# VectorE's order within a step of a dense stage: selection behind the block's addition, bias product ahead of it

## The edit

In each step `add_y(g, -1)`, the addition of the bias product in step 1, moves ahead of the window's addition (`finish_step`), and the preparation of the next block (`begin_block`: next index, column base, selection) moves ahead of the gates, the additions of `y` and the normalizations. At the last step of a group the order stays as it was.

```diff
                     for e in range(E0):
                         rest_of_h(g, e, 0)
+                        if e == 1:
+                            add_y(g, -1)
                         finish_step(e, begin, middle, end)
+                        if e + 1 < E0:
+                            at_step(e + 1, begin, end, begin_block)
                         if e == 0:
                             gates(g)
                             if not first:
                                 add_y(g - 1, E0 - 1)
                         else:
-                            if e == 1:
-                                add_y(g, -1)
                             add_y(g, e - 1)
                         if not first and e in (1, 2):
                             norm_last(g - 1, e - 1)
                         if e == E0 - 2 and not final:
                             norm_first(g + 1, 1)
-                        if e + 1 < E0:
-
-                            at_step(e + 1, begin, end, begin_block)
-                        elif not final:
+                        if e == E0 - 1 and not final:
                             rest_of_x(g + 1)
 
                             pick_first(g + 1)
```

## What the kernel has to compute

```python
x = x + _L0_gnn_ref(_layernorm(x), ...)      # kept rows gathered by src, summed by dst, over degree
x = x + _L0_ffn_ref(_layernorm(x)[None], ...)[0]

def _L0_ffn_ref(x, Wr, br, W1, ..., Wo, bo):  # 8 experts, D = H = 256
    w = softmax(mean(x, 0) @ Wr + br)
    h = relu(bn(einsum('bfd,edh->bfeh', x, W1) + b1))
    h = relu(bn(einsum('bfeh,ehk->bfek', h, W2) + b2))
    y = einsum('bfeh,ehd->bfed', h, Wo) + bo
    return einsum('bfed,fe->bfd', y, w)
```

## The kernel as it stood

| | |
|---|---|
| median of 3 runs | 6004.15 us |
| profiled execution, its own time | 5995.64 us |
| its span | 5994.0 us |
| mean granted TensorE clock | 0.872 |
| busy: TensorE / VectorE / ScalarE / GpSimd | 4703.6 / 3193.2 / 2015.3 / 3911.7 us |
| expert layers in the stage | 800 + 800 activations on ScalarE |

### Its profile

How to read it: one execution, slowest core, us unless ns; L and a number is a source line. 1 busy time by engine, 2 the same in 40 slices (tenths; PEclk the granted TensorE clock), 3 DMA queues, 4 the chain that set the end, 5 groups by cost and what they waited for, 6 DMA issues and landing times. The chain is left out here.

```text
span 5994.0 us, 113639 instructions
## 1 busy us (share of the span) xinstructions
PE 4703.6 (78%) x24380; PEld 3868.8 (65%) x24381; DVE 3193.2 (53%) x8738; ACT 2015.3 (34%) x3545; POOL 3911.7 (65%) x4124
## 2 busy tenths in 40 slices
PE   7755899999999999999756666666666666749998
PEld 3324788888888888888644444444444444649998
DVE  8873566666666666666523333333333232547665
ACT  4431345455555554555400000000000000536665
POOL 5566766766666666766077777777777776264554
PEclk8776899999999999999977878888888788559999
DMA  5557777887878878787155555555555555872211
GB/s 172 169 165 205 230 229 232 236 233 225 234 229 234 235 225 234 231 237 214 62 156 154 151 157 158 156 147 159 158 159 158 145 158 148 252 208 88 73 56 39
DMA packets 474391, 1065.32 MB, mean 178 GB/s; under 512 B 94949, under 2 KB 258702, under 8 KB 471032
## 3 DMA queue, kind: packets, MB, share of 16 engines
q0 software_dynamic: 235392, 695.75, 40.9%
q1 hardware_dynamic: 219257, 311.99, 17.0%
q10 hardware_dynamic: 19508, 55.45, 2.9%
HBM read 852.31 MB, written 212.77 MB: 178 GB/s over the span
## 5 line engine op out<-in xcount | busy, mean ns | idle before, releaser
L713 POOL DMA_INDIRECT b_rows<-kept_rows,b_index x1664 | 1659.5, 997 | 741.0 <-issue 453.3
L1490 POOL DMA_INDIRECT c_rows<-x_normed,c_index x1664 | 1578.9, 949 | 659.4 <-issue 471.5
L1517 PE MATMUL c_sum_ps<-c_rows,c_sel 128*128 128x256 f32 x3328 | 1110.3, 498 | 769.2 <-DMA c_rows<-x_normed,c_index 555.1
L1517 PEld LDWEIGHTS c_sum_ps<-c_rows,c_sel 128*128 128x128 f32 x3328 | 799.7, 250 | 1084.5 <-issue 472.3
L1153 ACT ACTIVATE b_h_part<-b_h_ps,b_shift,b_g 128x500 fp32r<-128x500 f32 x800 | 613.5, 767 | 881.6 <-PE b_h_ps L1012 881.6
L1319 DVE TENSOR_TENSOR b_h_part<-b_h_full,b_h_part 128x500 fp32r<-128x500 f32 x800 | 521.0, 678 | 346.0 <-ACT b_h_full L1153 256.0
L1044 PE MATMUL b_y_ps<-first_of_Wo,b_h_part 128*128 128x256 f32 x3200 | 630.0, 290 | 46.2 <-DVE b_acc L1309 34.7
L1594 DVE TENSOR_TENSOR c_win<-c_sum_ps,c_so_far 128x256 f32<-128x256 f32 x208 | 88.2, 424 | 1080.3 <-PE c_sum_ps L1517 979.1
L1562 ACT ACTIVATE c_sums_columns<-c_t_ps 128x500 f32<-128x500 f32 x50 | 27.4, 586 | 1885.3 <-PE c_t_ps L1527 1885.3
L1153 ACT ACTIVATE b_h_full<-b_h_ps,b_shift,b_g 128x500 f32<-128x500 f32 x800 | 612.8, 766 | 35.5 <-PE b_mix_ps L1063 35.5
L737 PE MATMUL b_sum_ps<-b_rows,b_sel 128*128 x1664 | 461.6, 310 | 193.7 <-DVE b_sel L782 100.6
(11 more groups left out here) (257 smaller groups left out, 8004.3 us busy)
## 6 DMA issues: line engine op xcount, KB each, us to landing
b_so_far<-sum SPq DMA_DIRECT2D x208, 128.5 KB
sum<-b_win SPq DMA_DIRECT2D x208, 128.5 KB
b_rows<-kept_rows,b_index POOLq DMA_INDIRECT x1664
c_rows<-x_normed,c_index POOLq DMA_INDIRECT x1664, 2.8
c_so_far<-sum SPq DMA_DIRECT2D x208, 128.0 KB, 2.3
sum<-c_win SPq DMA_DIRECT2D x208, 128.0 KB
kept_rows<-a_kept_parts SPq DMA_DIRECT2D x25, 896.0 KB
expert_rows<-c_zeros ACTq DMA_DIRECT2D x32, 520.0 KB
```

Source lines behind the costliest of these rows:

```text
L713: nc.gpsimd.indirect_dma_start(out=rows[:, r % 2, j, 0:2 * D].bitcast(F32), out_offset=None, in_=table, in_offset=bass.IndirectOffsetOnAxi ...
L1490: nc.gpsimd.indirect_dma_start(out=rows[:, r, j, :], out_offset=None, in_=M["xl"], in_offset=bass.IndirectOffsetOnAxis(ap=index[:, r, j:j ...
L1517: nc.tensor.matmul(sum_ps[:, r % 2, 0:D], sel[:, r % 2, j, :], rows[:, r, j, :], start=j == 0, stop=j == CH - 1).then_inc(rows_used, 1)
```

## Expected

The prediction took TensorE to bound the dense stage. Its terms, -34 us (bias addition), -10 us (selection) and +6 us (gather), summed to -38 us, from 6004 to 5966 us, range 5945 to 5988 us.

## Timing with the edit

Change in run time: +0.36%.

The kernel after takes 6020.9 us (median of 15 runs, 6011.53 to 6030.44) against 6004.15 us before (15 runs, 5984.56 to 6011.24): the ratio is 1.0036, 95% interval 1.0027 to 1.0046. It was forecast faster, at 5966 us, and is slower. The kernel before was measured again beside each later set of kernels, at medians of 6002.7, 5998.3 and 6002.0 us, so a difference between kernels of different sets is good to some 5 us.

The account below looks back on a forecast made before the run.

Parts of the forecast that it names:

- TensorE bounds the stage and only its idle time can be won or added: Dense stage, 1000 to 2400 us: TensorE busy 1319 of 1400 us, so only some of 81 idle us can return.
- The bias addition ahead of the window's addition returns nearly all of the 34.7 us: Once per group, TensorE's 25 waits for the bias product's addition, 34.7 us, nearly all vanish: 34 us saved.
- The selection 1.7 to 1.9 us earlier returns another 10 us: Next block's selection passes four additions at 478 ns; of 54.4 us in 39 TensorE waits, 10 us are saved.
- the 54.4 us: TensorE's 39 waits for a selection between 480 and 2950 us in the kernel before, as the prediction read them.
- blocks done one behind another: Blocks ahead of the first group and in the catch-up, order unchanged: said to hold a large part of 54.4 us.
- the additions of y: On VectorE they move 2.3 us later behind the selection; TensorE needs them only a step later, so no cost.
- The gather takes back 6 us: TensorE waits 82.3 us for rows; GpSimd waits 141.2 us for buffer release and follows an earlier one; 6 us charged.
- The strongest way to the other side: y's additions hold up the next product, 6020 us: y's additions, 2.3 us later, cost 0.3 us in 175 steps, adding 15 us: 6020 us; chance of slower 0.04.

## Afterwards

### Why the prediction was wrong

**The main cause.** The change moves two things: the addition of the bias product, in step 1 of a group, and the selection of the next block, in steps 0 to 6. It joins a gain of 33 us with a loss of some 52 us. With the bias product's addition moved alone the kernel took 5969.3 us. The selection's new place adds the 52 us in two ways. In step 0 it stands ahead of the gates, for which ScalarE's exponential and TensorE's transposes wait. On the kernel before, this move alone cost 41 us (6043.9 us). In the changed kernel with the selection put back in steps 2 and 6 alone the late gates leave 30 us (5999.6 us against 5969.3; 37 us against the 5962.7 us of a kernel with the selection early in steps 1, 3, 4 and 5 and the gates ahead of it). In steps 2 and 6 the selection no longer stands between the normalization and VectorE's subtractions of the rounded parts, and GpSimd's gathers of rows are then held beside VectorE's unbroken run: 36 of them take 1.9 us or more instead of 0.95, none did before, and putting the selection back in those two steps gives 21 us. The three parts, -33, +30 and +21 us, are differences along one chain of kernels, so they had to add up to about the measured +17; their sizes are the finding, not their sum.

TensorE's waits in the two traces say where the loss arises. The wait for the bias addition fell by 33 us, and the waits for a selection in the steps by 27. The gates added 37 us, the second layer's subtractions 27, and rows in the steps 19: +23 us together. TensorE's idle time in the stage grew by 18 us (154 to 173), its busy time did not (2265 and 2264), and the stage grew by 18 us.

**TensorE bounds the stage and only its idle time can be won or added.** Right, by the numbers just given, at the same granted clock of 0.98 between 1000 and 2400 us.

**The bias addition ahead of the window's addition returns nearly all of the 34.7 us.** Right: alone it gave 33 us, and TensorE's wait for it is 1.9 us in the changed kernel.

**The selection 1.7 to 1.9 us earlier returns another 10 us.** This is the step that failed: the selection's move, forecast as a gain of 10 us, costs some 52. The part that the prediction looked at came true and more. A large share of the 54.4 us (22.3) does belong to blocks done one behind another, and in the steps the waits for a selection fell from 32.1 to 4.8 us. The total, 53.0 us after, hides this, because in the catch-up more of the same waits are put down to the selection (33.7 us instead of 7.5) and fewer to rows (15.6 instead of 41.4).

What was put at nothing is the price. Moving work earlier on VectorE moves other work later, and the prediction asked this only of the additions of y. It did not ask it of the gates, which stood in the same step. The trace of before held the answer: in a group at 1566 us the last operation of the gates started 1.18 us ahead of the transposes that read them, and the selection with its index and base takes 2.2 us. TensorE waited 37.0 us for the gates, in 22 of 25 groups. Nor did it ask it of the second layer's subtractions, for which TensorE waited 29.9 us instead of 3.3, in steps 6 and 7, with the next group's normalization between them. As long as no gather was held, such waits only stood in for those for a selection: with the selection early only in steps 1, 3, 4 and 5 and the gates ahead of it, the subtractions were waited for 22.1 us instead of the 7.2 us of the bias part alone, selections in the steps for 25.3 instead of 35.5, and the kernel took 5962.7 us.

**The gather takes back 6 us.** It took nothing from the bias part: with that part alone rows and selections were waited for 134 us together, 137 before. What the prediction did not see is that VectorE's order sets the length of a gather. The gathers' mean rose from 997 ns to 1032 ns in the changed kernel, and TensorE's waits for rows in the steps from 22.8 to 41.5 us, 19 us instead of 6. With the gates computed ahead of the selection again, and nothing else changed back, the mean was 1053 ns, those waits were 53.2 us, and the time stayed at 6020.4 us though the wait for the gates was gone. With short waits of VectorE for its own results put around the subtractions of that kernel, order unchanged, the mean was 1009 ns, the waits 22.4 us and the time 5989.3 us.

**The strongest way to the other side: y's additions hold up the next product, 6020 us.** That the time is near the measured one is luck, for the mechanism is not the one at work. The additions of y stand behind the selection in steps 1, 3, 4 and 5 of the 5962.7 us kernel too. Only the bias product's weight loads waited for them, 10 us in the kernel with the gates ahead of the selection in step 0.

**What stays open.** The two delays do not add up simply. Late gates cost 41 us on the kernel before and 30 to 37 us beside the bias part. The early selection in steps 2 and 6 costs 21 us beside late gates, while early selection in steps 0 to 6 costs 51 us with the gates in time (6020.4 us against 5969.3). A gather can catch up while TensorE waits for the gates, which would fit; that was only argued. The 21 us are shown for the selection's place; how much of them is the held gathers and how much the later subtractions (29.9 us of waits, 19.7 with the selection put back) no run separates.

### What to carry to other kernels

When work is moved ahead on an in-order engine, list everything that it passes, and measure for each the slack to its first reader; the one with the least slack sets the price, even if it is a 0.2 us operation once in eight steps. When removing one new wait gives nothing back, look for a second delay beside it rather than drop the first: here the late gates without long gathers took back nearly all of the gain (6000 us), and the early selection with the gates in time took back all of it and more (6020 us). Where a matmul waits for two things, add the waits for both and sort them by place in the loop: the total for the selection stood still here (54 and 53 us) while it fell by 27 us in the steps. Where GpSimd issues gathers, compare their mean duration between the two traces early, since a changed order on VectorE can lengthen them (997 to 1032 ns here).

### What was not expected of the hardware

Whether a run of subtractions (two operands in SBUF, 0.68 us each) holds a gather goes with what precedes it on VectorE. I took all runs of three and more in the dense stage, 1.7 us or longer, with idle gaps of up to 0.15 us counted into a run. Directly behind a selection, no gather beside them took 1.6 us: in the kernel before (46 runs), with the bias part alone (44), with the selection early in steps 1, 3, 4 and 5 (69), and with it put back in steps 2 and 6 of the changed kernel (46). Directly behind a normalization, a gather of 1.6 to 3.0 us lay beside 36 of 46 runs in the changed kernel, 40 of 46 with the gates ahead of the selection, and 30 of 46 with the selection early only in steps 0, 2 and 6; directly behind additions of y, 22 of 22 and 14 of 22 in the last two. With VectorE's added short waits ahead of the run and inside it, 0 of 67. What makes a selection different is open; it reads two operands from SBUF as well.

The Trainium skill, "SBUF — State Buffer", section "Who interferes with whom", says that a VectorE instruction with two SBUF inputs contends with a GpSimd instruction that reads SBUF. The traces agree as far as the long gathers lie only beside such subtractions. The Trainium skill, "SBUF — State Buffer", section "SBUF: two separate sides", has whichever engine starts first hold the shared ports for the whole instruction. Here a gather was held over two to four of VectorE's instructions (2.1 to 3.0 us), and in other runs of the same instructions it was not held at all (0.95 us): for this case the measurement decides.
